# A layer of attention and experts on eight cores: bias columns loaded first, gate row and token sum moved, eighth expert computed like the others

## The chip, the cores and the metric

The kernel runs on one Trainium2 chip, on all eight cores. Each core computes one batch of 256 tokens, and no core talks to another. The metric is the time of one execution in microseconds, that of the slowest core. The engines are called by their names in the profile: PE is TensorE (PEld its weight loads), DVE is VectorE, ACT is ScalarE, POOL is GpSimd, SP is the engine that issues most of the loads.

## The reference, cut to what matters

The input has 8 batches of 256 tokens of width 128. Around both halves of the layer stands a modulation computed from a condition vector `c`. The attention has no softmax, and its twelve layers have 16 heads of width 8. The second half is a mixture of eight experts, of which the two best per token count.

```python
mod = (_silu(L0_c) @ L0_wmod).reshape(L0_c.shape[0], 6, 1, -1)      # sa, ca, ga, sb, cb, gb
ga = (2 * (ga >= 0) - 1) * jnp.maximum(jnp.abs(ga), 0.25)           # gb likewise
h = _layernorm(x, axis=-1) * (1 + ca) + sa
...
for i in range(12):
    qkv = x @ Wqkv[i].T + bqkv[i]
    att = jnp.einsum('bhqd,bhkd->bhqk', q, k) * scale
    y = jnp.einsum('bhqk,bhkd->bhqd', att, v)
    x = y @ Wproj[i].T + bproj[i] + x
...
x = x + ga * attention(h)
h = _layernorm(x, axis=-1) * (1 + cb) + sb
...
for e in range(8):
    h1 = jnp.einsum('btd,hd->bth', h, W1[e]) + b1[e]                # 512 wide
    a, b = jnp.split(h1, 2, axis=-1)
    g = a * jax.nn.sigmoid(b)
    out = out + (jnp.einsum('bth,dh->btd', g, Wo) + bo) * comb[..., e:e + 1]
x = x + gb * out
```

## The kernel before, in words

**Attention without scores.** As there is no softmax, the kernel carries two 128x128 tiles from layer to layer in place of the tokens: T (the map applied to the normalised input) and U (that map times the input's Gram matrix). They live in two PSUM banks to which each layer adds. In each layer TensorE computes k and gv, their product m (masked by heads), q and gq, then s = m q and gs = m gq, and from these the additions to T and U and the next layer's k and gv. Each of the products is 128x128 in float32, which takes two passes. To have the next layer's k and gv early, TensorE multiplies the weights of two layers in advance (`weights_ahead`), and ACT copies that product (`copy_ahead`). DVE copies k, gv, t, u, m, q and gq out of PSUM and adds their biases; ACT copies s and gs; GpSimd makes bias tiles.

**The start.** SP issues the loads of x, the layers' weights and the wide biases in the order in which they are needed. ACT's queue issues three: `c_mod` (the condition vector and a part of the modulation weights), `bkv_rows` (four bias rows of layers 0 and 1) and `bcol` (the columns of the q biases and of the projection biases). TensorE runs a few products of ones, then the modulation products (from `silu_bc` and `c_mod`), then the product that spreads the bias rows (`rows_mm`), then two streams over the normalised input, `ones_g` and `gram`, then layer 0's k and q. DVE computes `u0_shift` from ones_g and `u0` from gram, and in between, ahead of both, the running sum `beta` of the projection biases, for which it waits for `bcol`. U0 is an operand of layer 0's gv and gq.

**Each engine works strictly in the order in which its instructions are written**; a wait blocks all that is behind it. Semaphores order the engines among each other.

**The gate row.** The modulation gives a row `ga` of 128 gates for the attention's output. TensorE multiplies it at the end of layer 9 (`LAST - 2`), behind a wait for `u_ready`, into the bank in which U was accumulated; ACT copies it twice (as it is, and its absolute value) at the end of its part of layer 9, and DVE combines these in layer 10.

**The experts.** The hidden products have a high and a low part of float32r operands: for each unit n (expert e, token tile t) three products of 512 columns, h_hi by w1_hi, h_hi by w1_lo, h_lo by w1_hi. Six PSUM banks are the slots of the units in turn. A unit's bias is put into its slot ahead of them: by TensorE with a product of `sel_r` and `b1_parts`, or, for the units listed in `BY_ACT`, by ACT with a copy of a broadcast bias (`b1_wide`), when DVE has finished with the slot's unit before. ACT takes the sigmoid of the gate half, and DVE multiplies the halves and the token's weight (`gate`, which writes `gm`). Each frees a slot. GpSimd adds up the experts' `gm` in `acc`. TensorE then transposes `acc` and the last expert's `gm` together (`gather`), ACT copies that (`acc_t`), TensorE multiplies it with the output weights (`main_mm`), and DVE combines with the tokens.

**The last expert is different.** Seven experts are computed as told (14 units). The eighth, `TURNED`, is computed the other way round: its hidden units lie on partitions and the tokens along the row, so its gated product needs no transposition before the output product. It has 12 products of 256 columns (`turned_part`), two sigmoids and two gates with its biases as columns (`b1_cols`), four products with two passes each (`turned_product`), its own weights per token (`turned_share`) and its own last combination.

**The routing.** DVE finds the two best experts of each token out of the logits, in a row of small instructions, after `h_lo` and the token sum `x1` (the attention's output with its mean).

Of the kernel before, what the change touches and what calls it, by code (L numbers as in the profile page):

```python
# [23 lines left out]
def adaln_attention_moe(nc, x, c_mod, w_layer, b_kv, b_cols, wmod_rest, wg_t, w1_t, b1_sel, wo_t, bo_row, consts, out):  # L24
# [16 lines left out]
    TURNED = E - 1  # L41
    UNITS = TURNED * NT
    BY_ACT = (7, 9, 11, 13)

    with ExitStack() as ctx:  # L45
# [14 lines left out]
        ga_bank, a_bank, mod2_bank, wt_bank = u_bank, k_bank, gq_bank[:, 2 * P:2 * P + 2], spare_bank  # L60
# [8 lines left out]
        up_banks, gate_banks = (bank[:, 6, BOTH], bank[:, 7, BOTH]), (bank[:, 4, BOTH], bank[:, 5, BOTH])  # L69
        acc_banks, main_banks, turned_banks = bank[:, 0:2], bank[:, 2:4], bank[:, 4:6]  # L70

        def lost(layer):
# [12 lines left out]
        sel_r = sb("sel_r", [P, TURNED, P], F32R)  # L85
        b1_cols = sb("b1_cols", [P, 2 * NJ])
# [15 lines left out]
        b1_wide = sb("b1_wide", [P, TURNED - 3, H1])  # L102
# [36 lines left out]
        total, two, denom, inv, bo_share, turned_share = (  # L139
            sb(n, [P, NT]) for n in "total two denom inv bo_share turned_share".split())  # L140
        sig = sb("sig", [P, SLOTS, H])
        gm = sb("gm", [P, TURNED, NT, H])
        acc = sb("acc", [P, NT, H])
        acc_t = sb("acc_t", [P, NT, H])
        sig_turned, gm_turned = sb("sig_turned", [P, NJ, NTOK]), sb("gm_turned", [P, NJ, NTOK])
        base, out_sb = sb("base", [P, NT, P]), sb("out_sb", [P, NT, P])

        names = """rows_cleared rows_mm bkv_first_ready x_in c_mod_in wmod_in bcol_in bkv_rows_in bkv_second_in bkv_third_in bkv_in b1_sel_in b1_cols_in b1_wide_in small_in
# [12 lines left out]
            hidden_done sig_ready gm_ready acc_step gate_part_done up_part_done sig_turned_ready gm_turned_ready  # L161
            bias_written acc_turned acc_t_ready x1_bo_ready main_mm turned_mm base_ready out_ready""".split()
# [7 lines left out]
        def _(sp):  # L170
# [28 lines left out]
            sp.dma_start(b1_wide[:], b1_sel[3:TURNED, 0:H1].partition_broadcast(P)).then_inc(S["b1_wide_in"], 16)  # L199
            with nc.allow_non_contiguous_dma(reason="a row of 512 biases turned into columns"):  # L200
                sp.dma_start(b1_cols[:], b1_sel[TURNED, 0:H1].rearrange("(j p) -> p j", p=P)
                             ).then_inc(S["b1_cols_in"], 16)
# [7 lines left out]
        def _(pool):  # L210
# [51 lines left out]
            for layer in range(1, L):  # L262
# [10 lines left out]
                if layer == 6:  # L273
                    pool.wait_ge(S["b1_sel_in"], 16)
                    pool.wait_ge(S["parts_cleared"], 2)
                    nc.gpsimd.tensor_copy(sel_r[0:2 * E], sel_raw[:, 0:TURNED * P].rearrange("k (e p) -> k e p", e=TURNED)
                                          ).then_inc(S["sel_ready"], 1)
# [25 lines left out]
            for e in range(1, TURNED - 1):  # L303
# [9 lines left out]
        def _(pe):  # L313
# [68 lines left out]
            for layer in range(L):  # L382
# [5 lines left out]
                pe.wait_ge(S["gv_ready"], layer + 1)  # L388
                mm(m_bank[:, FIRST], k[:], gv[:]).then_inc(S["m_done"], 1)
# [37 lines left out]

                if layer + 2 <= LAST:
# [20 lines left out]
                if layer < LAST:  # L449
# [87 lines left out]
            def turned_part(dst, column, name):  # L537

                mm(dst, w1_hi[:, TURNED, column], h_hi[:], stop=False)
                mm(dst, w1_lo[:, TURNED, column], h_hi[:], start=False, stop=False)  # L540
                mm(dst, w1_hi[:, TURNED, column], h_lo[:], start=False).then_inc(S[name], 1)

# [26 lines left out]
            for t in range(NT):  # L569
                turned_product(0, t)  # L570
# [494 lines left out]
```

## Time and profile before

| | |
|---|---|
| median of 3 runs | 75.3 us |
| the runs | 76.81, 75.0, 75.3 us |
| the profiled execution | 74.95 us |
| its spans, cores 0 to 7 | 71.9, 73.2, 72.2, 72.1, 71.4, 71.9, 71.9, 71.5 us |
| TensorE busy, slowest core | 66.5 us (91%), 458 instructions |
| its weight loads | 60.4 us (82%) |
| VectorE, ScalarE, GpSimd busy | 43.6, 35.1, 40.9 us |
| loaded per core | 9.23 MB |

The spans go from a core's first to its last instruction; the time of an execution has something around them. A busy TensorE is not TensorE at its peak, since its products overlap. The page of the profile and the answers of the trace belong to core 1, the slowest, unless another core is named. Times in rows are microseconds from that core's start.

### The profile page before, as it was taken

To read this page: it belongs to the slowest core of one execution; us is meant where nothing else is said; L and a number is where in the kernel's file an instruction comes from. 1 tells how busy PE (TensorE), PEld (TensorE's weight loads), DVE (VectorE), ACT (ScalarE), POOL (GpSimd) and SP (SyncE) were. 2 spreads that over 40 slices of the span, in tenths; PEclk is the share of its full clock that TensorE was granted. 3 is DMA by queue.
4 is the path that set the end of the run, shared out by engine and by line. 5 is a ranking of instruction groups with operands and counts; after the bars stand their busy time and mean duration, and the time that the engine had idled before them with its cause. 6 is when DMAs were issued, how large, how long until landed. Compare 5 with 4: busy or idle time off the path is not lost.

```text
span 73.2 us, 1476 instructions; the slowest of 8 cores (71.4 to 73.2 us)
## 1 busy us (share of the span) xinstructions
PE 66.5 (91%) x458; PEld 60.4 (82%) x458; DVE 43.6 (60%) x167; ACT 35.1 (48%) x114; POOL 40.9 (56%) x72
## 2 busy tenths in 40 slices
PE   4999349999999999999999998989999999999960
PEld 4977249999999999999999998979857887889950
DVE  0063066154638255776868575864259999996660
ACT  0655040535442428396776864514422569667500
POOL 6227028006696663899999999000299009998000
PEclk9999995599999999999999999999999999999999
DMA  0987999999998999987500000000000000000002
GB/s 0 251 123 210 325 404 310 266 177 154 296 322 296 348 310 309 295 226 268 170 16 0 0 0 0 0 0 0 9 0 4 0 0 0 0 0 0 0 9 72
DMA packets 5114, 9.46 MB, mean 129 GB/s; under 512 B 1377, under 2 KB 2273, under 8 KB 4850
## 3 DMA queue, kind: packets, MB, share of 16 engines
q1 hardware_dynamic: 4672, 9.15, 43.5%
q10 hardware_dynamic: 434, 0.21, 1.0%
q8 instruction: 4, 0.07, 0.3%
q14 instruction: 4, 0.03, 0.1%
HBM read 9.23 MB, written 0.13 MB: 128 GB/s over the span
## 4 chain that ended last, share of the span: by engine, by line
PE 80%; DMA 10%; DVE 2%; issue 1%; POOL 1%; ACTq 1%; ACT 1%; DVEq 0%; POOLq 0%
PE bank L315 78%; DMA bcol_sb<-b_cols 10%; PE bank L318 1%; POOL bkv_rows L213 1%; ACT h_hi L683 1%; ACTq L586 1%; DVE u_t L750 0%; DVEq L45 0%; DVE u_shift L746 0%; DVE tu L777 0%; DVE gv L762 0%; DVE base L1010 0%; POOL ones L211 0%; DVE out_sb L1015 0%; DVE beta L742 0%
## 5 line engine op out<-in xcount | busy, mean ns | idle before, releaser
L252 POOL TENSOR_SCALAR gq_bias<-ones_g,bq_left 128x128 f32<-128x128 f32 x9 | 5.4, 600 | 8.7 <-ACT bq_left_mean L626 8.7
L755 DVE SCALAR_TENSOR_TENSOR k<-bkv_sb,bank 128x128 f32<-128x128 f32 x12 | 3.5, 288 | 10.9 <-PE bank L315 10.9
L248 POOL TENSOR_SCALAR gv_bias<-bkv_sb,g_col 128x128 f32<-128x128 f32 x11 | 6.6, 601 | 3.6 <-ACT g_col L614 3.6
L639 ACT ACTIVATE s<-bank 128x128 f32<-128x128 f32 x12 | 3.3, 277 | 10.9 <-PE bank L315 10.9
L255 POOL TENSOR_SCALAR u_bias<-ones_g,beta 128x128 f32<-128x128 f32 x10 | 7.6, 759 | 0.0
L315 PE MATMUL bank<-w_sb 128*128 128x256 f32 x22 | 7.2, 413 | 0.0
L315 PE MATMUL bank<-w_sb,tu 128*128 128x128 f32 x44 | 7.1, 282 | 0.0
L315 PEld LDWEIGHTS bank<-w_sb,tu 128*128 128x128 f32 x44 | 6.3, 199 | 0.3
L939 DVE SCALAR_TENSOR_TENSOR gm<-bank,kept,sig 128x256 f32<-128x256 f32 x14 | 6.2, 478 | 0.6 <-ACT sig L688 0.6
L315 PE MATMUL bank<-tu,w_sb 128*128 128x128 f32 x42 | 6.5, 275 | 0.0
L618 ACT ACTIVATE w_ahead<-bank 128x256 f32<-128x256 f32 x11 | 4.2, 383 | 4.4 <-PE bank L315 4.4
L688 ACT ACTIVATE sig<-bank 128x256 f32<-128x256 f32 x14 | 5.1, 380 | 2.1 <-PE bank L315 2.0
L315 PE MATMUL bank<-gv,k 128*128 128x128 f32 x24 | 5.6, 318 | 0.3 <-DVE gv L762 0.3
L315 PE MATMUL bank<-w_hi,h_hi 128*128 128x512 f32 x14 | 5.6, 402 | 0.2 <-ACT h_hi L683 0.2
L858 DVE TENSOR_TENSOR m<-bank,head_mask 128x128 f32<-128x128 f32 x12 | 3.5, 292 | 3.9 <-PE bank L315 3.9
L315 PE MATMUL bank<-w_hi,h_lo 128*128 128x512 f32 x14 | 5.6, 402 | 0.0
L309 POOL TENSOR_TENSOR acc<-acc,gm 128x256 f32<-128x256 f32 x8 | 5.6, 733 | 0.0
L315 PEld LDWEIGHTS bank<-tu,w_sb 128*128 128x128 f32 x42 | 5.6, 192 | 0.0
L315 PE MATMUL bank<-w_lo,h_hi 128*128 128x512 f32 x14 | 5.5, 394 | 0.0
L315 PEld LDWEIGHTS bank<-ones 128*128 128x128 f32 x20 | 4.1, 292 | 1.6 <-POOL ones L211 1.0
L315 PE MATMUL bank<-ones 128*128 128x128 f32 x20 | 4.3, 382 | 1.1 <-POOL ones L211 1.1
L282 POOL TENSOR_TENSOR w_lo<-w_sb,w_hi 128x512 fp32r<-128x512 f32 x4 | 5.1, 1268 | 0.0
(195 smaller groups left out, 185.8 us busy)
## 6 DMA issues: line engine op xcount, KB each, us to landing
w_sb<-w_layer SPq DMA_DIRECT2D x12, 320.0 KB, 9.5
w_sb<-w_t SPq DMA_DIRECT2D x2, 1024.0 KB, 17.5
bkv_sb<-b_kv SPq DMA_DIRECT2D x2, 512.0 KB, 10.9
b_wide<-b_sel SPq DMA_DIRECT2D x1, 1024.0 KB, 14.5
bkv_sb<-b_kv SPq DMA_DIRECT2D x1, 256.0 KB, 8.0
wmod_sb<-wmod_rest SPq DMA_DIRECT2D x1, 256.0 KB, 19.4
c_mod_sb<-c_mod ACTq DMA_DIRECT2D x1, 128.5 KB, 3.0
x_sb<-x SPq DMA_DIRECT2D x1, 128.0 KB, 3.2
```

Of the source, the lines that this page charges most:

```text
L248: nc.gpsimd.tensor_scalar(gv_bias[:, layer, :], bkv_sb[:, layer, SECOND], g_col[:], None, ALU.mult).then_inc(S["gv_bias_ready"], 1)
L252: nc.gpsimd.tensor_scalar(gq_bias[:, layer, :], ones_g[:], bq_left[:, layer:layer + 1], None, ALU.mult).then_inc(S["gq_bias_ready"], 1)
L255: nc.gpsimd.tensor_scalar(u_bias[:, layer, :], ones_g[:], beta[:, layer:layer + 1], None, ALU.mult).then_inc(S["u_bias_ready"], 1)
L282: nc.gpsimd.tensor_tensor(w1_lo[:, e, :], w1_sb[:, e, :], f32(w1_hi[:, e, :]), ALU.subtract).then_inc(S["low_by_pool"], 1)
L309: nc.gpsimd.tensor_tensor(acc[:, t], before, gm[:, e, t], ALU.add).then_inc(S["acc_step"], 1)
L315: return nc.tensor.matmul(dst, lhs_t, rhs, start=start, stop=stop, skip_group_check=True)
L618: nc.scalar.activation(w_ahead[:, layer % AHEAD, :], spare_bank[:, BOTH], ACT.Copy).then_inc(S["ahead_ready"], 1)
L639: nc.scalar.activation(s[:], s_bank[:, FIRST], ACT.Copy).then_inc(S["s_ready"], 1)
L688: nc.scalar.activation(sig[:, n % SLOTS, :], unit_slots[:, n % SLOTS, H:H1], ACT.Sigmoid).then_inc(S["sig_ready"], 1)
L755: nc.vector.scalar_tensor_tensor(out=k[:], in0=bkv_sb[:, layer, FIRST], scalar=1.0 / P, in1=k_bank[:, FIRST], op0=ALU.mult, op1=ALU.add).t ...
L858: nc.vector.tensor_tensor(m[:], m_bank[:, FIRST], head_mask[:], ALU.mult).then_inc(S["m_ready"], 1)
L939: nc.vector.scalar_tensor_tensor(out=gm[:, e, t, :], in0=unit_slots[:, n % SLOTS, 0:H], scalar=kept[:, t, e:e + 1], in1=sig[:, n % SLOTS, ...
```

## The change

- The load of the bias columns `bcol` is issued first on ACT's queue, ahead of `c_mod` and `bkv_rows`. ACT's two small operations on the columns and DVE's `beta` are moved behind `ones_g`, `g_col` and `u0`.
- The product of the gate row is moved from the end of layer 9 to the place between gs and the weights ahead, into the bank of m instead of u; ACT's two copies follow its copy of the weights ahead, and TensorE waits for them ahead of layer 10's m. The wait for `u_ready` is gone.
- The eighth expert is computed like the others: 16 units in place of 14, no turned products, and no second output product or combination. GpSimd adds twelve times in place of ten.
- ACT writes the biases of units 6, 7, 9, 11, 13 and 15, in place of 7, 9, 11 and 13. The broadcast bias load grows by one expert, and the load of the bias columns of the eighth expert is gone.
- The token sum `x1` is computed by GpSimd, behind its output gains, in place of DVE.
- `gather(t)` waits for the additions of its own token tile, in place of all.

```diff
-    BY_ACT = (7, 9, 11, 13)
+    UNITS = E * NT
+    BY_ACT = (6, 7, 9, 11, 13, 15)
...
-        ga_bank, a_bank, mod2_bank, wt_bank = u_bank, k_bank, gq_bank[:, 2 * P:2 * P + 2], spare_bank
+        ga_bank, a_bank, mod2_bank, wt_bank = m_bank, k_bank, gq_bank[:, 2 * P:2 * P + 2], spare_bank
...
@@ sync
-            sp.dma_start(b1_wide[:], b1_sel[3:TURNED, 0:H1].partition_broadcast(P)).then_inc(S["b1_wide_in"], 16)
-                sp.dma_start(b1_cols[:], b1_sel[TURNED, 0:H1].rearrange("(j p) -> p j", p=P)
-                             ).then_inc(S["b1_cols_in"], 16)
+            sp.dma_start(b1_wide[:], b1_sel[3:E, 0:H1].partition_broadcast(P)).then_inc(S["b1_wide_in"], 16)
@@ gpsimd
+            pool.wait_ge(S["xc1_ready"], NT)
+            for t in range(NT):
+                nc.gpsimd.tensor_scalar(x1[:, t, :], xc1[:, t, FIRST], xc1[:, t, MEAN_COL:WIDE], None,
+                                        ALU.add).then_inc(S["x1_ready"], 1)
-            for e in range(1, TURNED - 1):
+            for e in range(1, E - 1):
@@ tensor
+                if layer == LAST - 1:
+                    pe.wait_ge(S["ga_copied"], 2)
                 mm(m_bank[:, FIRST], k[:], gv[:]).then_inc(S["m_done"], 1)
...
                     mm(gs_bank[:, FIRST], m[:], gq[:]).then_inc(S["gs_done"], 1)
+                if layer == LAST - 2:
+                    pe.wait_ge(S["wmod_in"], 16)
+                    mm(ga_bank[:, FIRST], silu_bc[:], wmod_sb[:, 0, :]).then_inc(S["ga_row_mm"], 1)
...
-                    if layer == LAST - 2:
-                        pe.wait_ge(S["u_ready"], LAST)
-                        pe.wait_ge(S["wmod_in"], 16)
-                        mm(ga_bank[:, FIRST], silu_bc[:], wmod_sb[:, 0, :]).then_inc(S["ga_row_mm"], 1)
...
-            for j in range(NJ):
-                pe.wait_ge(S["gm_ready"], UNITS - SLOTS + 1 + j)
-                turned_part(gate_banks[j], slice(H + j * P, H + (j + 1) * P), "gate_part_done")
-            for j in range(NJ):
-                pe.wait_ge(S["gm_ready"], UNITS - 3 + j)
-                turned_part(up_banks[j], slice(j * P, (j + 1) * P), "up_part_done")
-            pe.wait_ge(S["acc_step"], (TURNED - 2) * NT)
             for t in range(NT):
+                pe.wait_ge(S["acc_step"], (E - 3) * NT + t + 1)
                 pe.wait_ge(S["gm_ready"], UNITS - 1 + t)
                 gather(t)
@@ scalar
+            act.dma_start(bcol_sb[:], b_cols).then_inc(S["bcol_in"], 16)
             act.dma_start(c_mod_sb[:], c_mod).then_inc(S["c_mod_in"], 16)
             act.wait_ge(S["rows_cleared"], 1)
             act.dma_start(bkv_rows[0:1, :], b_kv[0:2].rearrange("(o l) c -> o (l c)", o=1)).then_inc(S["bkv_rows_in"], 16)
-            act.dma_start(bcol_sb[:], b_cols).then_inc(S["bcol_in"], 16)
@@ vector
-            dve.wait_ge(S["bcol_in"], 16)
-            nc.vector.tensor_tensor_scan(beta[:], ones[:, 0:L], bcol_sb[:, 1, :], 0.0, ALU.mult,
-                                         ALU.add).then_inc(S["beta_ready"], 1)
             dve.wait_ge(S["shift_ready"], 1)
             dve.wait_ge(S["ones_g_mm"], 1)
...
                                            op0=ALU.mult, op1=ALU.add).then_inc(S["u0_ready"], 1)
+            dve.wait_ge(S["bcol_in"], 16)
+            nc.vector.tensor_tensor_scan(beta[:], ones[:, 0:L], bcol_sb[:, 1, :], 0.0, ALU.mult,
+                                         ALU.add).then_inc(S["beta_ready"], 1)
```

## Rows read from the trace of the kernel before

**Rows 1.** The cores: span and mean granted clock of TensorE.
```profile
core 1: 73.2 us, clock 0.977
core 2: 72.2 us, clock 1.000
core 3: 72.1 us, clock 0.999
```
**Rows 2.** The chain of work that ended last: start, length, what.
```profile
2.01 7.33 DMA bcol_sb<-b_cols
```
**Rows 3.** Core 1's start in order of time: start, length, engine, line, operation.
```profile
2.01 0.35 ACTq L587 DMA_DIRECT2D bcol_sb<-b_cols  x1
...
5.14 1.10 PE L315 MATMUL bank<-bkv_rows,ones 128*128 128x512 f32 x2
...
10.24 0.49 PE L315 MATMUL bank<-w_sb,u_t 128*128 128x128 f32 x2 [2.32 <-DVE u_t L750]
```
**Rows 4.** Stretches of core 1: busy PE, PEld, DVE, ACT, POOL; clock, DMA, GB/s.
```profile
11.40:14.40 3.00, 3.00 (x13) 2.77 (x12) 1.02 (x4) 0.81 (x3) 1.11 (x4) 0.50 1.07 280
```
**Rows 5.** Core 3's start in order of time.
```profile
5.76 2.05 PE L315 MATMUL bank<-bkv_rows,ones 128*128 128x512 f32 x2
...
9.64 0.35 DVE L746 TENSOR_SCALAR u_shift<-bank,shift 128x128 f32<-128x128 f32 x1 [0.74 <-PE bank L315]
...
10.48 0.30 PEld L315 LDWEIGHTS bank<-w_sb,u_t 128*128 128x128 f32 x2
```
**Rows 6.** Core 6's start in order of time.
```profile
5.83 0.30 PEld L315 LDWEIGHTS bank<-bkv_rows,ones 128*128 128x128 f32 x2 [0.34 <-DMA bkv_rows<-b_kv]
```
**Rows 7.** The first product of layers 8, 9 and 10, and the gate row's copy.
```profile
38.34 0.30 PEld L315 LDWEIGHTS bank<-gv,k 128*128 128x128 f32 x2
...
41.49 0.30 PEld L315 LDWEIGHTS bank<-gv,k 128*128 128x128 f32 x2
...
45.25 0.30 PEld L315 LDWEIGHTS bank<-gv,k 128*128 128x128 f32 x2
...
45.56 0.28 ACT L665 ACTIVATE raw_gates<-bank 128x128 f32<-128x128 f32 x1 [0.34 <-PE bank L315]
```
**Rows 8.** The experts in order of time; then two groups of the page.
```profile
56.26 0.67 DVE L922 TENSOR_SCALAR x<-xc 128x128 f32<-128x128 f32 x2
...
59.17 2.44 DVE L939 SCALAR_TENSOR_TENSOR gm<-bank,kept,sig 128x256 f32<-128x256 f32 x6
...
59.95 0.40 PE L315 MATMUL bank<-b_parts,sel_r 128*128 128x512 f32 x1
...
60.14 0.60 ACT L700 ACTIVATE bank<-b_wide 128x512 f32<-128x512 f32 x1 [0.31 <-DVE gm L939]
60.18 0.40 PE L315 MATMUL bank<-w_hi,h_hi 128*128 128x512 f32 x1
...
60.79 0.19 PEld L315 LDWEIGHTS bank<-w_hi,h_hi 128*128 128x128 f32 x1 [0.19 <-ACT bank L700]
...
61.92 5.62 POOL L309 TENSOR_TENSOR acc<-acc,gm 128x256 f32<-128x256 f32 x8
...
64.00 0.77 DVE L989 TENSOR_TENSOR turned_share<-kept,inv 128x2 f32<-128x2 f32 x1
...
L939 DVE SCALAR_TENSOR_TENSOR gm<-bank,kept,sig 128x256 f32<-128x256 f32 x14 | 6.2, 478 | 0.6 <-ACT sig L688 0.6
...
L688 ACT ACTIVATE sig<-bank 128x256 f32<-128x256 f32 x14 | 5.1, 380 | 2.1 <-PE bank L315 2.0
```
**Rows 9.** First and last of twelve turned products, and the tail.
```profile
66.48 0.28 PE L315 MATMUL bank<-h_hi,w_hi 128*128 128x256 f32 x1
...
67.77 0.28 PE L315 MATMUL bank<-h_lo,w_hi 128*128 128x256 f32 x1
...
68.52 0.82 ACT L710 ACTIVATE acc_t<-bank 128x256 f32<-128x256 f32 x2 [0.59 <-PE bank L318]
...
71.23 0.35 ACTq L713 DMA_DIRECT2D out<-out_sb  x1
```

More of the change, by code:

```diff
@@ L576, in _ @@
                 last.then_inc(S["main_mm"], 1)
-            pe.wait_ge(S["gm_turned_ready"], 2)
-            for t in range(NT):
-                turned_product(1, t).then_inc(S["turned_mm"], 1)
         @block.scalar
         def _(act):
+            act.dma_start(bcol_sb[:], b_cols).then_inc(S["bcol_in"], 16)
             act.dma_start(c_mod_sb[:], c_mod).then_inc(S["c_mod_in"], 16)
@@ L606, in _ @@
                                  ACT.Copy).then_inc(S["bkv_first_ready"], 1)
+            act.wait_ge(S["u0_shift_ready"], 1)
+            nc.scalar.activation(ones_g[:], ones_g_bank[:, FIRST], ACT.Copy).then_inc(S["ones_g_ready"], 1)
+            act.wait_ge(S["u0_ready"], 1)
+            nc.scalar.activation(g_col[:], gram_bank[:, P:P + 1], ACT.Copy).then_inc(S["g_col_ready"], 1)
             act.wait_ge(S["bcol_in"], 16)
@@ L653, in _ @@
                     copy_lost(1)
+                if layer == LAST - 2:
+                    act.wait_ge(S["ga_row_mm"], 1)
+                    nc.scalar.activation(raw_gates[:, FIRST], ga_bank[:, FIRST], ACT.Copy).then_inc(S["ga_copied"], 1)
+                    nc.scalar.activation(gate_size[:, FIRST], ga_bank[:, FIRST], ACT.Abs).then_inc(S["ga_copied"], 1)
                 if layer == 4:
@@ L662, in _ @@
                     round_weights(2 * (layer - 5) + 1)
-                if layer == LAST - 2:
-                    act.wait_ge(S["ga_row_mm"], 1)
-                    nc.scalar.activation(raw_gates[:, FIRST], ga_bank[:, FIRST], ACT.Copy).then_inc(S["ga_copied"], 1)
-                    nc.scalar.activation(gate_size[:, FIRST], ga_bank[:, FIRST], ACT.Abs).then_inc(S["ga_copied"], 1)
             act.wait_ge(S["a_done"], 1)
@@ L702, in _ @@
                 sigmoid(n)
-            act.wait_ge(S["b1_cols_in"], 16)
-            for j in range(NJ):
-                act.wait_ge(S["gate_part_done"], j + 1)
-                nc.scalar.activation(sig_turned[:, j, :], gate_banks[j], ACT.Sigmoid,
-                                     bias=b1_cols[:, NJ + j:NJ + j + 1]).then_inc(S["sig_turned_ready"], 1)
             for t in range(NT):
@@ L919, in _ @@
                                         f32(h_hi[:, t * P:(t + 1) * P]), ALU.subtract).then_inc(S["h_lo_ready"], 1)
-            dve.wait_ge(S["xc1_ready"], NT)
-            for t in range(NT):
-                nc.vector.tensor_scalar(x1[:, t, :], xc1[:, t, FIRST], xc1[:, t, MEAN_COL:WIDE], None,
-                                        ALU.add).then_inc(S["x1_ready"], 1)
             steps = [0]
@@ L988, in _ @@
             noted(nc.vector.tensor_tensor(bo_share[:], two[:], inv[:], ALU.mult))
-            noted(nc.vector.tensor_tensor(turned_share[:], kept[:, :, TURNED], inv[:], ALU.mult))
             gate(SLOTS + 3)
@@ L998, in _ @@
                                                in1=x1[:, t, :], op0=ALU.mult, op1=ALU.add).then_inc(S["x1_bo_ready"], 1)
-            dve.wait_ge(S["b1_cols_in"], 16)
-            for j in range(NJ):
-                dve.wait_ge(S["sig_turned_ready"], j + 1)
-                dve.wait_ge(S["up_part_done"], j + 1)
-                nc.vector.scalar_tensor_tensor(out=gm_turned[:, j, :], in0=up_banks[j], scalar=b1_cols[:, j:j + 1],
-                                               in1=sig_turned[:, j, :], op0=ALU.add, op1=ALU.mult
-                                               ).then_inc(S["gm_turned_ready"], 1)
             dve.wait_ge(S["x1_bo_ready"], NT)
@@ L1009, in _ @@
                 dve.wait_ge(S["main_mm"], t + 1)
[L1010 to L1017 removed]
+                nc.vector.scalar_tensor_tensor(out=out_sb[:, t, :], in0=main_banks[:, t, FIRST], scalar=inv[:, t:t + 1],
+                                               in1=x1_bo[:, t, :], op0=ALU.mult, op1=ALU.add).then_inc(S["out_ready"], 1)
 def kernel(L0_attn_inputs_embeds, L0_attn_Wqkv, L0_attn_bqkv, L0_attn_Wproj, L0_attn_bproj, L0_ffn_Wg, L0_ffn_W1,
```

53 lines of the change are left out of this document (12 added, 41 removed).

## The prediction

> **What bounds the kernel now.** I read the list of cores first, then the chain of work that ended last, then three stretches in order of time: the start, the seam between layers 9 and 10, and the experts. The slowest core ends at 73.2 us, while two of the others stand at 72.1 and 72.2 [rows 1]. The profiled execution took 74.95 us, so 1.75 us lie around the slowest span. The median of the three runs shown, 75.3, is 0.35 above it (75.0 and 76.81 are the others), and I build the sum on 74.95.
>
> On core 1 the chain begins with the load of the bias columns, from its issue at 2.01 for 7.33 us [rows 2]. DVE takes its instructions in order and has the scan for beta ahead of u0_shift and u0, so TensorE sits idle for 2.32 us until u0 is there at 10.24 [rows 3]. After that stretch the granted clock of this core drops to 0.50 from 11.4 to 14.4 (1.2 GHz in place of 2.4) [rows 4]; no other core shows that drop, and this one is the slowest by 1.0 us. From there to the end TensorE's line fills the chain.
>
> Core 3 tells another story. The view of clocks has nothing below full for it in this stretch, but its product of the four bias rows takes 2.05 us where core 1 needs 1.10 [rows 3, 5], the ratio of the two levels. There u0_shift waits 0.74 us for TensorE, not for the bias columns, and u0's product can be loaded at 10.48 [rows 5]. Cores 0 and 2 show the same. So eight cores reach u0 at nearly the same time for two reasons: five because the columns are late, three because TensorE still runs at the lower level. The time is that of the slowest.
>
> **The change part by part.** *Bias columns first.* They are issued at about 0.8 instead of 2.01, and beta moves behind u0, so nothing of u0 waits for them. What is left ahead of u0's product is TensorE's own order: on a core at the full level, from the bias rows' product at 5.14 [rows 3] (0.25 later, see below) over 1.10 for it, 0.25 of ones and 0.9 of ones_g and gram, with 0.35 each for u0_shift and u0, of which the first lies beside gram; that is about 8.3 instead of 10.24, a gain of 1.95. The stall behind which layer 0 begins disappears, and with it the idle stretch ahead of core 1's fall of the clock: 3.0 us at half pace are worth 1.5 at most, and the distance to the next core, 1.0, is what the execution gains.
>
> What is late next? First, the weights: layer 2's are issued right behind the columns' old place and share the DMA engines with all that is ahead; the columns land at 9.34 [rows 2], so I put theirs at 10 to 12, an estimate; they are wanted some 2.5 us after u0's product, at 10.8. That takes 0 to 1.2 of the 1.95 back, on the fast cores alone. Second and more important, the cores of core 3's kind gain nothing: their u0_shift was not waiting for the columns. They lose instead, because c_mod is now issued second: the issue of the columns takes 0.35 of ACT's queue [rows 3], and c_mod leads to silu, the modulation products, the bias rows and ones_g, all in TensorE's order. Bounds for that delay: nothing (ACT's table load stands beside it), to 0.8 (its packets among those of layer 0's weights). I take 0.25, nearer to the issue time. Third, bkv_rows is issued 0.1 later and behind two others. On core 6 TensorE already waited 0.34 us for it, until 5.83 [rows 6]; with all else 0.25 later I cost it at 0, range 0 to 0.4 (a worse case is a rival).
>
> *Gate row.* Before, TensorE waits for u of layer 10 at the end of layer 9 and then multiplies the gate row. The weight loads of the first product of layers 8, 9 and 10 start at 38.34, 41.49 and 45.25: 3.15 and 3.76, so the seam costs 0.61 [rows 7]. Moved between gs and the product of weights ahead, it costs its two passes, 0.22, in a stream that is full; saved 0.39. The two ACT copies begin at 45.56 now [rows 7] and take 0.44 together. In the new place they follow the copy of w_ahead and end about 44.85, and the first product of layer 10 now waits for them (the row lies in m's bank) at 44.9. TensorE's whole layer 10 is queued behind that wait. Its slack is under 0.1, so I take a saving of 0.35, between 0.2 and 0.4. DVE needs the copies at 46.4 only.
>
> *Eighth expert.* Removed: twelve half-width products from 66.48 to the end of the stream, pace 0.116, 1.39 us [rows 9]; four products of turned units; two sigmoids, two gates, turned_share and two last combinations. Added: units 14 and 15, six products of 0.232 and unit 14's bias, 1.62; unit 6's bias goes from TensorE to ACT, minus 0.23. The sum for TensorE is 0.00: its last expert product still starts at 67.65. What follows was hidden under the turned products and is now bare: sigmoid 0.38 and gate 0.48 of unit 15 [rows 8], with handovers 0.07, to 68.97; turning 0.6, the copy of acc_t 0.41, two main products 0.65, one combination 0.35, issue of the output at about 71.05. Now it is at 71.23 [rows 9], since the two turned products and their combination come after the main ones. Gain 0.18.
>
> *Biases by ACT.* ACT copies unit 6's bias too, 0.60 [rows 8]. It can start when unit 0's gate is done. Gates start at 59.17; the token sum, 0.67 for two on DVE just ahead of the routing [rows 8], leaves, so I take them 0.5 earlier, 58.7. Unit 6's bias is then written at 59.85, wanted at 59.95. Unit 7's follows after a sigmoid and is written at 60.74 as now, where TensorE's load already waited 0.19 for it [rows 8], but it is wanted 0.22 earlier. Stall 0.22. If routing gains nothing, both biases are late, 0.5. I take 0.3. The later ones (9, 11, 13, 15) have 0.2 to 0.5 to spare. The biases' broadcast load grows from 1024 to 1280 KB and the 4-byte column load goes; both lie before 40 us, far from 60.
>
> *Token sum on GpSimd.* Two sums of some 0.6 behind wo_gain, 56.65 to 57.85, hidden: GpSimd's next work waits for unit 2's gate. From there it has twelve additions instead of ten: eight take 5.62 [rows 8], 0.70 each, so the last ends at 60.0 + 8.4 = 68.4, wanted at 68.97. Cover 0.5; without the earlier routing hardly any.
>
> The row for turned_share shows 0.77 us for two elements while GpSimd adds [rows 8]: an operation of DVE that reads SBUF twice can be held up by it. The Trainium skill ("SBUF — State Buffer", Who interferes with whom) says that such a pair excludes each other for the whole instruction; the row agrees. By that rule the one addition of the routing that reads two tiles, at about 57.6, would wait for the end of the token sums at 57.85, and routing gains 0.2 in place of 0.5. That side is inside the 0.22 to 0.5 above.
>
> The sum on the cores of core 3's kind, the slowest once core 1's clock doesn't fall: 72.2 + 0.25 (c_mod) - 0.35 (gate row) - 0.18 (tail) + 0.3 (biases) = 72.2. With 1.75 around it, 74.0 us: 1.3% under the profiled execution, 1.7% under the median.
>
> **The rivals.** *Gain on every core.* Either no core stays at the lower level through the start, or c_mod isn't delayed and the bias copies fit, more of the gain shows. The first: 71.9 - 0.8 - 0.35 + 0.1 = 70.9, time 72.6. The second: 72.2 - 0.35 - 0.18 + 0.1 = 71.8, time 73.5. Against the first speaks that three of eight cores do it now; for the second, that ACT's table load starts earlier. Together 0.32.
>
> *No gain.* Some core still has its clock fall, or several small delays (c_mod 0.8, biases 0.5) add up: 72.2 + 0.8 - 0.35 - 0.18 + 0.5 = 73.0, time 74.7 to 75.3. Chance 0.12.
>
> *bkv_rows takes the place of the columns.* This ends slower. In the kernel before, the third load on ACT's queue needed 7.33 us [rows 2], the two ahead of it much less. Now bkv_rows is the third. Its product stands in TensorE's order ahead of ones_g, so the whole start hangs on it. If it lands like the columns did, at 1.6 + 7.3 = 8.9, then with 4.7 from there to u0's product at the lower level (5.76 to 10.48 [rows 5]) that product starts at 13.6, 3.1 later than on core 3 now. The span is 72.1 + 3.1 - 0.35 - 0.18 + 0.3 = 75.0, and with a fall of the clock behind so long an idle stretch, as core 1 had it, 76.0: a time of 76.8 to 77.8, I take 77.3. It turns the gain into a loss from a landing of 7.3 on, and passes 2% at 8.7. Against it: it is a single packet on one engine, and the columns are 128; it is issued only 0.1 later than now. Chance 0.07.
>
> The Trainium skill ("DMA: Bandwidth & Descriptors", Queues, rings and completion order) says each DMA engine takes turns between the queues that have work for it. By that rule the columns, alone on ACT's queue once c_mod was through, should have been served long before 9.34, so the trace doesn't follow it here; trusted, it would put the last rival near 0.
>
> **How the numbers follow.** Forecast 0.49 (73.7 to 74.6), more gain 0.32, no gain 0.12, bkv_rows 0.07. Some 2% is what a measurement here can tell from no change, and of the median 75.3 this is 1.5. Faster by over 2% (under 73.8): the second rival's time and an edge of the forecast, 0.36. Slower by over 2%: 0.07. Within: 0.57. The range for 8 in 10 takes in gain without delay below (73.0) and the sum of delays above (75.4).
>
> **What would show it.** Right: no idle of 2 us on TensorE before u0's product; no fall of the clock at 11 us; cores with a 2 us product of bias rows end last, near 72.2, others near 70.5; 3.35 to 3.4 from layer 9's first product to layer 10's; a load that waits 0.2 to 0.3 at unit 6 or 7; output issue 3.4 after the last expert product. Wrong: TensorE waiting for bkv_rows past 6.5; a c_mod landing later than 4.6; GpSimd's last addition ending what TensorE waits for; the slowest core at the full level through its start.

## The result: slower, and the profile after

The changed kernel takes 78.0 us (median of 4 runs, 77.51 to 78.62) beside 75.59 for the kernel before (4 runs, 75.0 to 76.81). The ratio is 1.035, with a 95% interval of 1.021 to 1.049: slower, by over 2%, and outside my range of 73.0 to 75.4. The profiled execution took 78.62 us. Ratios here and below compare only runs in the quicker of two states that a program on all eight cores shows, so a ratio need not be the quotient of two medians.

All eight cores are longer. These are the spans and mean granted clocks:

```profile
core 0: 76.1 us, clock 0.955
...
core 4: 73.4 us, clock 0.977
core 5: 76.9 us, clock 1.000
```

The lowest of the eight is 73.4, where the highest of before was 73.2 [rows 1]. Core 5 is the slowest; its chain of work that ended last (start, length, what) begins like this:

```profile
0.81 0.43 ACTq L559
1.27 7.56 DMA c_mod_sb<-c_mod
8.85 0.21 ACT sig_c L568
9.09 0.41 ACT silu_bc L570
9.54 41.81 PE bank L313 x310
```

Where the columns' load stood in the chain of before, with 7.33 us from 2.01 [rows 2], there is now c_mod's, with 7.56 from 1.27. The same start in order of time:

```profile
0.81 0.43 ACTq L559 DMA_DIRECT2D bcol_sb<-b_cols  x1
...
1.05 3.36 PE L313 MATMUL bank<-ones 128*128 128x128 f32 x14 [1.05 <-POOL ones L204]
...
1.27 0.48 ACTq L560 DMA_DIRECT2D c_mod_sb<-c_mod  x1
1.79 0.59 ACTq L562 DMA_DIRECT2D bkv_rows<-b_kv  x1
...
8.85 0.20 ACT L568 ACTIVATE sig_c<-c_mod_sb 128x1 f32<-128x1 f32 x1 [4.94 <-DMA c_mod_sb<-c_mod]
...
9.54 1.02 PE L313 MATMUL bank<-silu_bc,c_mod_sb 128*128 128x1 f32 x4 [4.71 <-ACT silu_bc L570]
...
10.42 2.06 PE L313 MATMUL bank<-bkv_rows,ones 128*128 128x512 f32 x2
...
14.30 0.35 DVE L713 TENSOR_SCALAR u_shift<-bank,shift 128x128 f32<-128x128 f32 x1 [3.02 <-PE bank L313]
...
15.27 0.67 PE L313 MATMUL bank<-w_sb,u_t 128*128 128x128 f32 x2
```

Read from below: u0's product (w_sb by u_t) starts at 15.27, against 10.24 to 10.5 before [rows 3, 5]. u_shift waited for TensorE, not for the columns, so that part of the edit did what it says. But TensorE itself sat idle for 4.71 us for silu, and ACT for 4.94 us for c_mod. Then the bias rows take 2.06, the length of the lower of TensorE's two levels [rows 5], although this view grants a clock of 1.00. That 1.00 is no evidence of the level: the clock records of core 5 begin only at 16.02, and the view counts a stretch without records as full.

I cut the span of every core at two instructions, u0's product and the first product of the experts' stream, which gives three stages. The spans are printed to 0.1 us, so the last row is good to about 0.05.

| stage | before | after | difference |
|---|---|---|---|
| c_mod has landed | 3.75 to 4.37 | 6.25 to 8.83 | +2.3 to +4.9 |
| start to u0's product | 9.83 to 10.56 | 11.87 to 15.27 | +2.0 to +5.0 |
| u0's product to the first expert product | 43.31 to 43.38, core 1 44.78 | 42.88 to 43.33 | -0.04 to -0.5, core 1 -1.7 |
| first expert product to the end | 18.14 to 18.27 | 18.39 to 18.48 | +0.23 |

The seam behind layer 9 on core 5 (first products of layers 9 and 10, gate row and its copy), answering to [rows 7]:

```profile
45.29 0.30 PEld L313 LDWEIGHTS bank<-gv,k 128*128 128x128 f32 x2
...
48.10 0.27 ACT L631 ACTIVATE raw_gates<-bank 128x128 f32<-128x128 f32 x1
48.65 0.30 PEld L313 LDWEIGHTS bank<-gv,k 128*128 128x128 f32 x2
```

It takes 3.36 where it took 3.76, and the load at 48.65 has no wait beside it. The experts on core 5, answering to [rows 8, 9]:

```profile
58.45 0.48 PE L313 MATMUL bank<-w_hi,h_hi 128*128 128x512 f32 x1 [0.25 <-ACT h_hi L658]
...
62.08 2.05 DVE L906 SCALAR_TENSOR_TENSOR gm<-bank,kept,sig 128x256 f32<-128x256 f32 x5
...
64.83 7.00 POOL L307 TENSOR_TENSOR acc<-acc,gm 128x256 f32<-128x256 f32 x10
...
71.19 0.40 PE L313 MATMUL bank<-w_hi,h_lo 128*128 128x512 f32 x1
71.34 0.48 DVE L906 SCALAR_TENSOR_TENSOR gm<-bank,kept,sig 128x256 f32<-128x256 f32 x1 [0.35 <-ACT sig L663]
...
71.97 0.41 PE L316 MATMUL bank<-ident,acc 128*128 128x128 f32 x2 [0.38 <-POOL acc L307]
72.04 0.48 DVE L906 SCALAR_TENSOR_TENSOR gm<-bank,kept,sig 128x256 f32<-128x256 f32 x1 [0.22 <-ACT sig L663]
...
74.90 0.37 ACTq L683 DMA_DIRECT2D out<-out_sb  x1
```

Gates start 3.63 behind the first product (4.15 before, by [rows 8] and core 1's first product at 55.02), so the routing gained 0.5. GpSimd's twelve additions end at 71.83, in the same moment as the gate of unit 14 at 71.82. The output is issued 3.71 behind the last expert product, 71.19.

### The profile page after: what moved, and what is told of

The parts are those of the page before. It is cut to its first block, busy times and chain, and to the rows that moved or that the text cites. A ratio compares the mean times of both kernels' runs of the same rounds, so it can differ in the third digit from the quotient of the medians.

```text
span 76.9 us, 1447 instructions; the slowest of 8 cores (73.4 to 76.9 us)
## 1 busy us (share of the span) xinstructions
PE 67.8 (88%) x444; PEld 60.3 (78%) x444; DVE 41.6 (54%) x162; ACT 35.6 (46%) x116; POOL 43.5 (57%) x76
## 4 chain that ended last, share of the span: by engine, by line
PE 67%; DMA 10%; issue 9%; DVE 5%; POOL 2%; ACT 1%; POOLq 1%; ACTq 1%
PE bank L313 65%; DMA c_mod_sb<-c_mod 10%; POOL acc L307 2%; PE bank L316 2%; DVE gm L906 2%; POOLq L44 1%; ACT h_hi L658 1%; ACTq L559 1%; ACT silu_bc L570 1%; DVE below L919 0%; DVE out_sb L969 0%; DVE gv L733 0%; DVE equal L925 0%; DVE kept L939 0%; DVE over L924 0%
## 5 line engine op out<-in xcount | busy, mean ns | idle before, releaser
L906 DVE SCALAR_TENSOR_TENSOR gm<-bank,kept,sig 128x256 f32<-128x256 f32 x16 | 7.4, 481 | 2.8 <-ACT sig L663 2.8
L663 ACT ACTIVATE sig<-bank 128x256 f32<-128x256 f32 x16 | 5.9, 381 | 2.7 <-PE bank L313 2.7
L307 POOL TENSOR_TENSOR acc<-acc,gm 128x256 f32<-128x256 f32 x10 | 7.0, 743 | 0.0
L313 PE MATMUL bank<-w_hi,h_hi 128*128 128x512 f32 x16 | 6.5, 408 | 0.3 <-ACT h_hi L658 0.3
L313 PE MATMUL bank<-w_sb 128*128 128x256 f32 x22 | 6.6, 381 | 0.0
L313 PE MATMUL bank<-w_hi,h_lo 128*128 128x512 f32 x16 | 6.4, 400 | 0.0
L313 PE MATMUL bank<-w_lo,h_hi 128*128 128x512 f32 x16 | 6.3, 394 | 0.0
L313 PE MATMUL bank<-ones 128*128 128x128 f32 x20 | 4.8, 414 | 1.1 <-POOL ones L204 1.1
L313 PE MATMUL bank<-silu_bc,c_mod_sb 128*128 128x1 f32 x4 | 1.0, 358 | 4.7 <-ACT silu_bc L570 4.7
## 6 DMA issues: line engine op xcount, KB each, us to landing
c_mod_sb<-c_mod ACTq DMA_DIRECT2D x1, 128.5 KB, 7.6
```

Source lines behind the costliest of these rows:

```text
L307: nc.gpsimd.tensor_tensor(acc[:, t], before, gm[:, e, t], ALU.add).then_inc(S["acc_step"], 1)
L313: return nc.tensor.matmul(dst, lhs_t, rhs, start=start, stop=stop, skip_group_check=True)
L663: nc.scalar.activation(sig[:, n % SLOTS, :], unit_slots[:, n % SLOTS, H:H1], ACT.Sigmoid).then_inc(S["sig_ready"], 1)
L906: nc.vector.scalar_tensor_tensor(out=gm[:, e, t, :], in0=unit_slots[:, n % SLOTS, 0:H], scalar=kept[:, t, e:e + 1], in1=sig[:, n % SLOTS, ...
```

## The experiments

All but the two with nothing beside c_mod were compared with the kernel before on the same chip; a ratio is to that, with its 95% interval. "Landing" is the time at which c_mod's load signals its completion, over the eight cores of the profiled execution; on core 5 of the changed kernel that is 8.83, while its last packet ends at 8.37.

**The order of loads alone.** The kernel before with one line moved:

```diff
+            act.dma_start(bcol_sb[:], b_cols).then_inc(S["bcol_in"], 16)
             act.dma_start(c_mod_sb[:], c_mod).then_inc(S["c_mod_in"], 16)
...
-            act.dma_start(bcol_sb[:], b_cols).then_inc(S["bcol_in"], 16)
```

> The kernel before with one edit: the bias columns are issued first on ACT's queue, ahead of c_mod and bkv_rows. Theory A (the loads' order alone makes the kernel slower: c_mod, issued at 1.27 beside layer 0's weights, lands 2 to 5 us later): c_mod lands at 6 to 9, TensorE idles 2 to 5 us before the modulation products, u0's product starts at 12 to 15.3 instead of 9.8 to 10.6, and the time is 78 to 79.5. Theory B (the loss comes from the experts and the additions on GpSimd): no slower than before, 74 to 76, with u0's product at 8.5 to 10.5.

Measured: 78.09 us, ratio 1.055 [1.047, 1.062]. Landing 5.87 to 8.35, u0's product at 11.98 to 14.62, spans 73.6 to 76.2. Nothing else moved: 43.31 to 43.55 and 18.15 to 18.29 in the other two stages. On core 5:

```profile
8.37 0.20 ACT L593 ACTIVATE sig_c<-c_mod_sb 128x1 f32<-128x1 f32 x1 [4.45 <-DMA c_mod_sb<-c_mod]
```

This one line gives all of the loss: 78.09 us, where the whole change took 78.0. Its ratio is higher because the kernel before took about 74.0 beside it (78.09 / 1.055) and 75.59 beside the change.

**The change with the old order of loads.** The same edit, undone in the changed kernel.

> The changed kernel with the three loads of ACT's queue in their old order (c_mod, bkv_rows, columns); beta stays behind u0. Theory A: c_mod lands at 3.8 to 4.4 again, u0's product starts at 8.3 on cores whose TensorE is at the full level and at 10.0 to 10.5 on the others, from there the stretch of the layers is 0.35 shorter and the experts with their tail 0.23 longer than before: slowest span 72.0 to 72.5, time 73.5 to 74.5. Theory B: 77 to 78, as the changed kernel.

Measured: 73.82 us, ratio 0.998 [0.995, 1.001]. Landing 3.71 to 4.83, and u0's product at 8.17 on one core and 10.25 to 10.96 on seven. The bias rows on core 6 and core 0, then their u0 products:

```profile
5.28 1.10 PE L313 MATMUL bank<-bkv_rows,ones 128*128 128x512 f32 x2
...
8.17 0.49 PE L313 MATMUL bank<-w_sb,u_t 128*128 128x128 f32 x2 [0.23 <-DVE u_t L717]
```
```profile
5.58 2.05 PE L313 MATMUL bank<-bkv_rows,ones 128*128 128x512 f32 x2
...
10.31 0.49 PE L313 MATMUL bank<-w_sb,u_t 128*128 128x128 f32 x2
```

So with c_mod first the prediction's picture holds: a core at the full level reaches u0 at 8.2 (I had 8.3), a core at the lower one at 10.3, and the time is that of the latter. It gains nothing measurable, because the seam's 0.4 and the tail's 0.2 are all that such a core sees.

**c_mod first on its queue, but issued later.** Is it the place behind the columns, or the moment? In the kernel before, ACT's wait for the cleared rows goes ahead of c_mod: it stays first, and is issued at 1.52.

```diff
-            act.dma_start(c_mod_sb[:], c_mod).then_inc(S["c_mod_in"], 16)
             act.wait_ge(S["rows_cleared"], 1)
+            act.dma_start(c_mod_sb[:], c_mod).then_inc(S["c_mod_in"], 16)
```

> The kernel before with one edit: ACT waits for the cleared bias rows (about 1.5 us) before it issues c_mod, which stays first on its queue. Theory A1 (what counts is that c_mod is issued after layer 0's weights): c_mod lands at 6 to 9, as in the changed kernel, and the time is 78 to 80. Theory A2 (what counts is a load ahead of it on ACT's queue): c_mod lands 0.7 later than before, at 4.5 to 5.1, and the time is 75 to 76.5.

Measured: 77.96 us, ratio 1.051 [1.043, 1.060]; landing 6.52 to 8.17. With nothing ahead of it on its queue it is as late as behind the columns. So a load ahead of it on its queue is not needed for the delay. On core 6:

```profile
1.27 1.40 SPq L172 DMA_DIRECT2D w_sb<-w_layer  x3
1.52 0.38 ACTq L585 DMA_DIRECT2D c_mod_sb<-c_mod  x1
...
8.19 0.20 ACT L593 ACTIVATE sig_c<-c_mod_sb 128x1 f32<-128x1 f32 x1 [3.80 <-DMA c_mod_sb<-c_mod]
```

**Layer 0's weights behind c_mod.** In the changed kernel SP waits ahead of them, so they are issued at 1.52, after c_mod's 1.27.

```diff
             sp.dma_start(x_sb[:], x.rearrange("(t p) c -> p t c", p=P)).then_inc(S["x_in"], 16)
+            sp.wait_ge(S["rows_cleared"], 1)
             load_layer(0)
```

> The changed kernel with one edit: SP waits for the cleared bias rows (about 1.5 us) before it issues layer 0's weights, so c_mod, at 1.27 behind the columns, is issued ahead of them. Theory A1: c_mod lands at 4.2 to 4.8, u0's product starts at 8.7 to 11, time 74 to 75.5. Theory A2: c_mod lands at 6 to 9 still, and the time is 77.5 to 79.

Measured: 77.23 us, ratio 1.043 [1.029, 1.057]. Landings of 3.91, 4.64, 5.35, 5.52, 6.56, 6.83, 6.99 and 7.72: one core as good as before, one nearly, four late. An advantage of 0.25 us over the weights isn't enough, and my theory that their order alone decides falls in its pure form. On core 5, one of the late ones:

```profile
7.74 0.20 ACT L569 ACTIVATE sig_c<-c_mod_sb 128x1 f32<-128x1 f32 x1 [3.83 <-DMA c_mod_sb<-c_mod]
```

**Nothing beside c_mod.** The order-alone kernel with SP held until c_mod is in (`c_mod_in` awaited ahead of them, so no weights beside it); then with x held too. These are profiles, not timed comparisons.

```diff
             sp.dma_start(x_sb[:], x.rearrange("(t p) c -> p t c", p=P)).then_inc(S["x_in"], 16)
+            sp.wait_ge(S["c_mod_in"], 16)
             load_layer(0)
```

> The kernel before with the columns' load issued first (as in the run of that order alone, where c_mod, issued at 1.27, landed at 5.87 to 8.35), and layer 0's weights and all that follow them held on SP's queue until c_mod has landed. Only x, issued at 0.80, and the columns are ahead of c_mod. Theory A, competition: c_mod was late because layer 0's weights, issued in the same moment, were served beside and before it; with them gone it lands at 3.7 to 4.4 on all eight cores, and the DMA engines show one burst that ends there. Theory B, a pause: the engines stop serving shortly after 4 us whatever is queued, and what isn't through by then waits for the next burst; then c_mod, issued 0.46 later than in the kernel before, still lands past 5 on some or all cores although nothing competes. Either way the kernel is slow as a whole, since layer 0's weights come 3 us or more later; the landing is what is read.

> As the run with nothing beside c_mod, but x is held on SP's queue as well until c_mod has landed, so that the columns' load of 12 KB is all that was issued ahead. Theory A, competition: c_mod lands about 3 us after its issue at 1.27, so at 4.0 to 4.4 on all cores, the same as or a little sooner than with x ahead. Theory B, a pause at a fixed time: on some or all cores it lands past 5 here too. The kernel as a whole is slower still, since x comes 3 us later; the landing is what is read.

Measured: without the weights beside it c_mod, still issued at 1.27, lands at 3.47, 3.56, 4.66, 4.70, 4.71, 4.87, 5.05 and 5.21, where it landed at 5.87 to 8.35 with them. With x held as well it lands at 4.38 to 4.72. The times of these kernels (74.42, 76.71, beside one run of before at 75.96) have no interval. So both theories have a part: the weights cost 2.4 to 3.1 us of the landing (lowest to lowest, highest to highest), and something else parts the two cores at about 3.5 from the six that are 1.1 to 1.7 later. It looks like a pause of the DMA engines in the rate at which they moved bytes, in 40 slices of 0.25 us from 0 to 10, on core 5 of the changed kernel and of the kernel without weights beside c_mod:

```profile
GB/s 0 0 0 0 0 0 0 18 135 283 178 31 51 102 158 162 86 29 0 25 80 185 232 275 295 262 334 279 330 340 305 297 303 336 332 363 381 432 383 432
```
```profile
GB/s 0 0 0 0 0 0 0 72 155 232 244 311 54 0 0 0 12 21 8 0 0 0 51 143 82 256 348 399 399 420 369 318 328 389 295 143 127 145 102 129
```

In the changed kernel a first burst seems to end at about 4.5 and the next to begin at 5.0, although the weights of layers 0 to 2 (320 KB each) had been issued by 2.3. In the other nothing seems to move from 3.25 to 4.0, though the last of c_mod is still to come. But this view books a packet's bytes at the packet's start, and the records of the single packets show no pause. On core 5 of the changed kernel 12 packets are under way at 4.5 and at 4.75: eight packets of the weights that started between 3.39 and 3.81 took 1.47 to 2.42 us each, where a packet of that size (2560 bytes) has a median of 0.10 between 6 and 10 us. In the kernel without weights beside it, c_mod has 128 packets of 1028 bytes with a median of 0.05. On cores 3 and 7, where it lands at 3.56 and 3.47, none took over 0.25 us; on each of the six late cores one to eight took 1.07 to 1.65. Core 5 has two of them, 1.23 and 1.09 us long, under way in the stretch that looks empty. So what parts the six from the two is a few slow packets. In the kernel before no packet of c_mod took over 0.46. Why single packets take 15 to 35 times as long at the start isn't shown by any run.

The same records show the competition. In the kernel before, c_mod's first packet started at 2.03 to 2.49 and the first of layer 0's weights at 2.81 to 3.14, when 68 to 111 of c_mod's 128 packets had started. In the changed kernel the weights were first (2.45 to 2.74, c_mod 2.60 to 3.65), and by the start of c_mod's 116th packet 117 to 161 packets of SP's queue had started beside them: nearly one for one, slow ones among them.

**How late may c_mod be?** The kernel before with c_mod issued at 1.06, still ahead of the weights' 1.27; `neg_half_built` is signalled just then.

```diff
+            act.wait_ge(S["neg_half_built"], 1)
             act.dma_start(c_mod_sb[:], c_mod).then_inc(S["c_mod_in"], 16)
```

> The kernel before with c_mod held until about 1.06 us (ACT waits for a small tile of GpSimd), first on its queue and still ahead of layer 0's weights at 1.29. If every tenth counts, c_mod lands at 4.2 to 5.5 and u0's product starts at 10.5 to 12. If only the order against layer 0's weights counts, it lands at 4.0 to 4.6 and the time is as before, within 0.5.

Measured: 74.87 us, ratio 1.003 [0.997, 1.010]. Landing 3.44 to 4.66 and 5.58 on one core; 0.25 us of delay cost nothing that can be measured in the time, though the core with 5.58 starts u0's product at 12.01.

**The columns second.** The order c_mod, columns, bkv_rows in the kernel before.

```diff
             act.dma_start(c_mod_sb[:], c_mod).then_inc(S["c_mod_in"], 16)
+            act.dma_start(bcol_sb[:], b_cols).then_inc(S["bcol_in"], 16)
             act.wait_ge(S["rows_cleared"], 1)
```

> The kernel before with the columns issued second, between c_mod and bkv_rows. c_mod keeps 3.8 to 4.4. The columns, issued at 1.27 with layer 0's weights, land at 5 to 8 in place of 8.3 to 9.5, and bkv_rows, at about 1.8, at 4.5 to 7.3: TensorE then waits for bkv_rows on some cores, and the time is 0 to 1.5 over before. If the columns' load can be moved up at no cost, the time is as before or 0.5 less.

Measured: 75.11 us, ratio 1.014 [1.005, 1.022]. c_mod is on time (3.61 to 4.05), but the columns still need until 6.06 to 8.43, and bkv_rows, issued at 1.80 in place of 1.52, now lands at 4.58 to 6.53. On core 7 TensorE waits for it:

```profile
6.57 0.30 PEld L315 LDWEIGHTS bank<-bkv_rows,ones 128*128 128x128 f32 x2 [1.34 <-DMA bkv_rows<-b_kv]
```

That is my last rival's mechanism in a small form: 0.3 us later at issue, up to 1.3 us of waiting.

**The parts on their own.** The kernel before with only the gate row moved (its lines as in the diff of the change), and with only the experts' part.

> The kernel before with the gate row's part alone: its product and copies moved. From layer 9's first product to layer 10's 3.36 to 3.40 in place of 3.76, the stretch from u0's product to the first expert product 42.97 in place of 43.37, time 0.4 us shorter, ratio 0.995. Rival (TensorE waits for ACT's copies ahead of layer 10): 3.6 or more, ratio 0.998 to 1.0.

Measured: 74.07 us, ratio 0.995 [0.993, 0.998]. The middle stage is 42.96 to 43.02 against 43.37, so -0.40. Core 0, first products of layers 9 and 10, 3.36 apart:

```profile
40.14 0.30 PEld L315 LDWEIGHTS bank<-gv,k 128*128 128x128 f32 x2
...
43.50 0.30 PEld L315 LDWEIGHTS bank<-gv,k 128*128 128x128 f32 x2
```

> The kernel before with the eighth expert's part of the change alone (16 units, six biases by ACT, token sum on GpSimd, gather by token tile); loads, beta and gate row as before. Theory A: from the first expert product to the end 18.4 to 18.5 us in place of 18.14 to 18.27, all else as before: 0.2 to 0.3 us slower, ratio 1.003. Theory B (the experts carry the loss): 2 us slower, ratio 1.03. My forecast's sum had +0.12 for it.

Measured: 74.74 us, ratio 1.010 [1.003, 1.018]. The last stage is 18.37 to 18.47 against 18.14 to 18.29, so +0.2; the start and the middle are those of the kernel before, but for core 4, whose columns landed at 10.47 (span 73.2), and core 7, which waited for bkv_rows until 6.58 (span 73.1). These two are starts as the old order can have them, and they may be why the ratio is above the 1.003 of 0.2 us. The eighth expert's rewriting is a small loss.

**The other half of the start: TensorE's level.** Old order of loads, beta behind u0, the gate row moved, and one warm-up product of ones more or less.

```diff
-WARM_UP, UNTIL_W, UNTIL_A = 8, 1, 1
+WARM_UP, UNTIL_W, UNTIL_A = 9, 1, 1
```

> The kernel before with the gate row moved, beta behind u0, the loads in their old order, and 9 products of ones in place of 8 at the start, so that TensorE hardly idles before the modulation products at 4.7 to 4.9. If the idle 0.2 to 0.6 us there is what keeps some cores at the lower level until 9.5, fewer cores or none do the bias rows' product in 2.05 us, u0's product starts at 8.2 to 8.6 on most, and the time is 1 to 2 us under that of the kernel before. If not, three or more cores stay at 10.3 to 10.9, and the time is as before less 0.4.

> As the kernel with 9, but with 11 products of ones: TensorE is busy without a gap, and the modulation products start at 5.3 to 5.7 where it is at the lower level. If being busy matters, no core has a 2 us product of bias rows, u0's product starts at 8.5 to 9.5 everywhere and the slowest span is 70.5 to 71. If not, the start is 0.5 to 0.8 later than with 9: 10.9 to 11.4 on the cores at the lower level.

> The same as the kernel with 9 products of ones but with 8, as before: loads in their old order, beta behind u0, gate row moved. It prices the one product. If idle time ahead of the modulation products keeps cores at the lower level, three or more cores do the bias rows in 2.05 us and start u0's product at 10.2 to 10.9, time 73.3 to 74 (ratio 0.993). If the ninth product did nothing: 72.3 to 73, as with 9.

Measured: 9 products 72.8 us, ratio 0.984 [0.979, 0.990]; 11 products 72.76, 0.987 [0.982, 0.991]; 8 products (with the rest the same) 73.53, 0.994 [0.989, 0.999]. With 8, four cores do the bias rows in 2.05 and end at 71.4 to 71.7, four in 1.10 and end at 69.4 to 70.7. Cores 0 and 4 of it:

```profile
4.71 1.01 PE L315 MATMUL bank<-silu_bc,c_mod_sb 128*128 128x1 f32 x4
...
5.58 2.06 PE L315 MATMUL bank<-bkv_rows,ones 128*128 128x512 f32 x2
```
```profile
4.71 0.61 PE L315 MATMUL bank<-silu_bc,c_mod_sb 128*128 128x1 f32 x4
...
5.18 1.10 PE L315 MATMUL bank<-bkv_rows,ones 128*128 128x512 f32 x2
```

With 9, every core needs 1.10 to 1.47 for them and reaches u0 by 9.16. Core 7 has the longest:

```profile
5.77 1.47 PE L315 MATMUL bank<-bkv_rows,ones 128*128 128x512 f32 x2
```

One profile each is not many, and the intervals of 9 and 8 products just touch; but in the kernels with 9 or more none of 24 cores did the bias rows in over 2 us, and in every kernel with 8 at least two of eight did. What is left are the columns: on cores of the kernels with 9 and 11 products where they land at 9.3 to 10.3 the middle stage takes 43.8 to 44.4 in place of 43.0.

**The columns within c_mod's load.** On top of the kernel with 9 products, `b_cols` is laid behind the modulation weights in one array, so that 24 more columns of c_mod's load bring it.

```diff
-        c_mod_sb = sb("c_mod_sb", [P, 1 + 2 * P])
+        c_mod_sb = sb("c_mod_sb", [P, 1 + 2 * P + 2 * L])
...
-        bcol_sb = sb("bcol_sb", [P, 2, L])
+        bcol_sb = c_mod_sb[:, 1 + 2 * P:].rearrange("p (a l) -> p a l", a=2)
...
-            act.dma_start(bcol_sb[:], b_cols).then_inc(S["bcol_in"], 16)
```

> The kernel with 9 products of ones, gate row moved and beta behind u0, and the bias columns as 24 more columns of c_mod's load (1124 bytes per partition in place of 1028), with no load of their own. If a load's landing goes by when it is issued, c_mod and the columns land at 3.8 to 4.4, no core waits for them any more, cores with 44.2 from u0's product to the first expert product come down to 43.0 to 43.5, and the slowest span is 70.0 to 70.8, time 71.8 to 72.7. If the longer rows push c_mod back, it lands at 4.8 or later and the time is 73 or more.

Measured: 72.18 us (72.07 to 72.54), ratio 0.973 [0.966, 0.981], the best of all and ahead of both kernels. The ratio is that of all the edits together; the columns' part of it is the step from 0.984, on another chip and with intervals that overlap, so it is read from the stages. Landing 3.60 to 4.22, u0's product at 8.11 to 9.03, the middle stage 42.95 to 43.09 on all cores, spans 69.4 to 70.3. Core 0:

```profile
3.87 0.20 ACT L592 ACTIVATE sig_c<-c_mod_sb 128x1 f32<-128x1 f32 x1 [0.33 <-DMA c_mod_sb<-c_mod]
...
5.03 1.10 PE L315 MATMUL bank<-bkv_rows,ones 128*128 128x512 f32 x2
...
8.18 0.49 PE L315 MATMUL bank<-w_sb,u_t 128*128 128x128 f32 x2 [0.23 <-DVE u_t L746]
```

This is what the edit wanted, the columns early at no one's expense.

## Why the prediction was wrong, step by step

- **The delay of c_mod, taken as 0.25 with bounds of 0 and 0.8: wrong, and alone the cause.** It was 2.3 to 4.9 us at the landing and 2.0 to 5.0 at u0's product. The order-alone kernel gives all of the loss, and undoing the order removes it. I priced the delay by the issue (0.35 to 0.5 us of ACT's queue) and bounded it by nothing and by a share of packets. But the trace of before had the right row on the first line of its chain: a load issued at 2.01 landed 7.33 us later [rows 2], and c_mod, issued at 0.81, about 3 us later (the first line of the table above). Between these two prices the moved load, issued at 1.27, could fall. The upper end of its landing was then 1.27 + 7.33 = 8.6, which is 4.8 after core 1's 3.81, and the bound should have been 4.8, not 0.8.
- **The rival "bkv_rows takes the place of the columns": the right mechanism with the wrong load.** It put 7.3 us on the third load of the queue and gave 77.3 us, close to the 78.0 measured, at a chance of 0.07; that it came so close is luck. bkv_rows landed at 4.54 to 7.33 and was never waited for; c_mod, the second, came in late. I had tied the slow landing to the place in the queue and the kind of load. The c_mod-held run shows that the delay needs nothing ahead on the queue, and the run without weights beside c_mod that most of it comes from what is issued on the other queue by then.
- **The weighing of the rule of turns: misread.** In the changed kernel c_mod (128.5 KB) was issued at 1.27 together with layer 0's weights (320 KB, on SP's queue) and landed 0.16 to 0.19 us behind them on every core. The Trainium skill ("DMA: Bandwidth & Descriptors", Queues, rings and completion order) has an engine take turns between queues with work, and change over at packets, not by bytes. Both loads are 128 packets in the records (1028 and 2560 bytes), so by that rule the smaller one need not end first, and the nearly one-for-one count of packets above agrees with it. For the columns of the kernel before, the count is 144 to 267 packets of SP's queue beside 116 of theirs, less even than one for one. So the rule gave me no reason to put the rival near 0: with turns by packets, a small load waits for a large packet at each turn, and some of these took over 1.4 us.
- **The two kinds of cores: right.** With the old order and beta behind u0, u0's product came at 8.1 to 8.3 on cores at the full level and at 10.2 to 10.4 at the lower one, 10.96 on a core where c_mod landed at 4.83.
- **No fall of the clock: wrong.** Cores 0 and 4 of the changed kernel fell to half the clock while TensorE waited for c_mod or soon after (from 8.13, and from 8.91, which is 1.4 behind the wait's end), as core 1 had behind its wait for u0 [rows 4]. This time it ended within 0.5 us of the start of u0's product, so the middle stage, 44.78 on core 1 before, was 43.05 there and no more than 43.33 on any core. Core 0, busy PE, PEld, DVE, ACT, POOL; clock, DMA, GB/s:

```profile
9.50:12.50 3.00, 3.00 (x9) 1.97 (x10) 0.41 (x2) 1.21 (x4) 0.00 (x0) 0.50 1.02 334
```

- **The gate row, 0.35 saved: right.** 0.40, alone and in the change; 3.36 from layer 9 to 10 where I had 3.35 to 3.4.
- **The experts: right in sign, and small.** I had -0.18 for the tail and +0.3 for the biases, +0.12 in all; it was +0.23. From first to last expert product it took 12.74, which is 0.11 more than the 12.63 of my sum without stalls (67.65 less 55.02), not 0.3. The tail was 3.71 and not 3.4.
- **Routing and additions: the times right, the cover not.** The routing gained 0.5, and the additions ended 13.38 behind the first expert product, as worked out (68.4 less 55.02). But the first transposition needs them at 13.4 and not at 13.95, since it belongs to unit 14 while my figure was unit 15's. The cover of 0.5 was none: TensorE's wait at 71.97 is charged to GpSimd.

Of the signs of error that I named, a c_mod landing past 4.6 was the one that came on all cores, and the additions showed too.

## What to carry to other kernels

A load that heads the longest chain of a kernel is best issued ahead of the big loads on the other queues: here a 12 KB load put before it moved its issue from 0.81 to 1.27, beside the weights, and that cost 2 to 5 us. So price a move on a queue by how long nearby loads took from issue to landing, not by the time of the issue. Bring small data within the load that is already first. Where the start of a kernel has TensorE waiting, see how long its early products take (here 1.10 or 2.05 for the same one): one more warm-up product moved the ratio from 0.994 to 0.984, and the view's clock of 1.00 did not show the level. And before you read a pause from a rate of bytes, ask at which end of a packet its bytes are booked.

## What the hardware showed that I had not expected

- **Landing by the moment of issue**, for c_mod's 128.5 KB: issued at 0.81, 2.8 to 4.0 us later; at 1.06, 2.4 to 4.5; at 1.27 together with layer 0's weights, 4.6 to 7.6; at 1.27 with them held 0.25, 2.6 to 6.5; at 1.27 with nothing beside it, 2.2 to 3.9; at 1.52, 0.25 behind them, 5.0 to 6.7.
- **Single packets can be 15 to 35 times slower than the rest** at the start of a kernel: 1.07 to 1.65 us for 1028 bytes where the median is 0.05 (with no weights beside them), up to 2.6 us for 2560 bytes where it is 0.10 later on. They look like a pause in the view of rates. Why they are slow is open.
- **Weights held for 2 to 4 us cost less than c_mod's delay**: with SP held until c_mod was in, u0's product came at 8.07 to 11.16, where the same kernel without that wait had 11.98 to 14.62.
